# Softmax weights transposed by DMA without normalising them, outputs multiplied by spread inverse row sums

## The chip, the cores and the metric

One of the eight cores of a Trainium2 chip runs the kernel, as one program in one launch. The metric is the device time in microseconds; lower is better. TensorE (PE) multiplies matrices into PSUM; VectorE (DVE), ScalarE (ACT) and GpSimd (POOL) work on tensors; SyncE (SP) issues the DMAs. Each engine has its own instruction stream, and they meet through semaphores.

## The reference

Two layers over x (2 x 256 tokens, 512 wide) and a context (2 x 512 x 512). The first has a product of fake-quantised matrices and a gated feed-forward part; the second has cross attention and a mixture of eight experts, one per token. The change is in the cross attention, with 32 query heads of 128 columns on 8 key/value heads, for each of the two batches:

```python
q = (hidden_states @ q_proj_w.T).reshape(B, Q, NUM_HEADS, HEAD_DIM).transpose(0, 2, 1, 3)
k = (cross_attention_states @ k_proj_w.T).reshape(B, KV, NUM_KV_HEADS, HEAD_DIM).transpose(0, 2, 1, 3)
v = (cross_attention_states @ v_proj_w.T).reshape(B, KV, NUM_KV_HEADS, HEAD_DIM).transpose(0, 2, 1, 3)
q = rmsnorm(q, q_norm_w)
k = jnp.repeat(k, n_rep, axis=1)
v = jnp.repeat(v, n_rep, axis=1)
k = rmsnorm(k, k_norm_w)
scores = jnp.einsum('bhqd,bhkd->bhqk', q, k) * scale + attention_mask
```

What follows is the softmax of the scores, its product with v, and a projection by `o_proj_w`, added to the input. 256 queries meet 512 keys per head.

## The kernel before

The kernel is written engine by engine, with the order of each engine's instructions set by hand and semaphores between them. Each f32 value that enters a matmul is split into a high and a low f16 part, and the helper `three` does three matmuls (high-high, high-low, low-high) for each product. Its matmul line, L1274, thus stands for nearly all matmuls. The stages follow one another: keys, quantised product, values, feed-forward, queries, attention, output projection (`o_step`), experts.

The attention stage has 16 groups g, one per key/value head and batch, and in each eight units u: four query heads times two tiles of 128 queries, k = 8g + u being the unit's number. A unit's scores are a 128x512 tile (queries on partitions, keys along the row). A pair is four units, that is two heads of 256 queries; the product with the values is made per pair, in four steps of 128 keys, as a 128x512 tile with the head's columns on partitions.

In the order of one unit the engines do this:

- TensorE (`attend` at L1458) multiplies the scores of unit u into bank u % 4, does one of four steps of the values' product of an earlier pair (bank 6 or 7), and transposes the weights of an earlier unit by four f32 transposes of 128x128 (L1484, banks 4 and 5).
- VectorE (`attend` at L1103) takes a reciprocal of an earlier row sum (L1109), subtracts the low part of the transposed weights (L1122), adds the mask to the scores and takes their minimum of the negated row (L1128).
- ScalarE (`attend` at L694) copies the transposed weights' high part out of PSUM (L706) and does the exponential with its row sum (L711), whose accumulator is read by an instruction of its own.
- GpSimd (`normalise`, L456) multiplies the exponentials by the inverse row sum, in query layout.

Once per pair ScalarE cuts the high part of the outputs (`o_hi_part`, L691) and VectorE the low part (`o_lo_part`, L1099), into the place of the queries already used. ScalarE does it behind the exponential of u = 0 and u = 4, VectorE behind the minimum of u = 1 and u = 5:

```python
                if u == 0 and not (isinstance(g, int) and g < 2):
                    o_hi_part(g - 2, 1)
                if u == 1 and not (isinstance(g, int) and g < 2):
                    o_lo_part(g - 2, 1)
```

`xn` has four slots of 128x512 f32 for the exponentials. In the query stage before, the same kind of work runs another way: ScalarE and VectorE normalise the queries (L503, L816), VectorE writes their high part (L1051), GpSimd subtracts for the low part (L448), and SP issues a DMA transpose of both parts together, 128x1024 f16 in SBUF (`turn_q`, L366). SP also loads the stream of weights by `load_item` (L329), 1 MB an item, into a ring of two slots; ScalarE (L483) and VectorE (L786) cut each item into its parts.

## Time and profile before

| what | value |
|---|---|
| median of 3 runs | 675.53 us (674.9 to 676.16) |
| the profiled execution | 675.21 us |
| its span, first to last instruction | 673.4 us |
| mean granted clock of TensorE | 0.986 of full |
| TensorE, VectorE, ScalarE, GpSimd busy | 635.2, 488.3, 409.3, 246.2 us |

The times of single instructions in the rows come from the profiled execution. Busy time is the union of an engine's instructions, and matmuls are pipelined, so that a busy TensorE need not be at its peak. In the timeline neighbours on an engine overlap: the distance of two starts is what one costs the engine when it doesn't wait. A note in square brackets says how long the engine was idle before and who ended that. The chain of waits goes back from the last instruction, at each step to what released it.

### The profile page before, as it was taken

How to read it: one execution, taken by the hardware profiler on the slowest of the kernel's cores; microseconds unless marked ns; L12 is line 12 of the kernel's file. 1: busy time of each engine (PE TensorE's matmuls, PEld its weight loads, DVE VectorE, ACT ScalarE, POOL GpSimd, SP SyncE). 2: the span in 40 equal slices, each digit the busy share in tenths (PEclk: the TensorE clock that was granted, in tenths of full speed). 3: DMA queues.
4: the chain of work that ended last, by engine and by line, in shares of the span. 5: the costliest groups of instructions: out<-in, count | busy, mean ns of one | idle time of the engine just before them, and what ended most of it. 6: DMA issues, size and time to landing. Idle time of an engine off the chain costs nothing.

```text
span 673.4 us, 12136 instructions
## 1 busy us (share of the span) xinstructions
PE 635.2 (94%) x3282; PEld 326.5 (48%) x3282; DVE 488.3 (73%) x1114; ACT 409.3 (61%) x1115; POOL 246.2 (37%) x203
## 2 busy tenths in 40 slices
PE   3979999999998999979999999999999999995997
PEld 1435544444443444435666666666666444443443
DVE  4896885567677787877888888888888545377433
ACT  4756445555554687777888888888888435342201
POOL 0390014354400555556565666556565000003000
PEclk9998999999999999998999999999999999997999
DMA  6921103345310598782000000000000354510001
GB/s 214 422 88 62 64 0 113 123 168 196 136 62 1 133 185 222 195 199 67 2 0 0 0 0 0 0 0 0 0 0 0 147 229 157 237 63 0 1 1 63
DMA packets 44428, 59.79 MB, mean 89 GB/s; under 512 B 35176, under 2 KB 35304, under 8 KB 40560
## 3 DMA queue, kind: packets, MB, share of 16 engines
q1 hardware_dynamic: 44400, 59.45, 27.6%
q8 instruction: 14, 0.23, 0.1%
q14 instruction: 14, 0.11, 0.1%
HBM read 50.00 MB, written 1.05 MB: 76 GB/s over the span
## 4 chain that ended last, share of the span: by engine, by line
PE 68%; issue 14%; DVE 8%; POOL 6%; ACT 2%; DMA 1%; POOLq 0%; SPq 0%; DVEq 0%; ACTq 0%
PE bank L1274 55%; PE bank L1484 8%; POOL arena L448 5%; PE bank L1573 1%; DMA arena<-in_stream 1%; PE bank L1607 1%; DVE arena L939 1%; POOL arena L458 1%; DVE arena L859 1%; DVE arena L796 1%; ACT arena L503 1%; DVE arena L816 1%; DVE ln_st L790 1%; PE bank L1292 1%; DVE arena L824 0%
## 5 line engine op out<-in xcount | busy, mean ns | idle before, releaser
L1274 PE MATMUL bank<-arena 128*128 128x512 f16 (+1 forms) x2448 | 560.8, 382 | 21.5 <-DVE arena L835 10.2
L1274 PEld LDWEIGHTS bank<-arena 128*128 128x128 f16 (+1 forms) x2448 | 239.0, 98 | 284.0 <-issue 14.5
L458 POOL TENSOR_TENSOR arena<-arena,inv_p 128x512 f32<-128x512 f32 x128 | 133.2, 1042 | 86.6 <-DVE inv_p L1109 86.5
L1122 DVE SCALAR_TENSOR_TENSOR arena<-bank,arena 128x512 f16<-128x512 f32 x128 | 87.9, 687 | 28.5 <-PE bank L1274 14.2
L786 DVE SCALAR_TENSOR_TENSOR arena<-arena 128x512 f16<-128x512 f32 (+1 forms) x104 | 72.4, 750 | 38.3 <-ACT arena L483 38.3
L706 ACT ACTIVATE arena<-bank 128x512 f16<-128x512 f32 x128 | 76.4, 597 | 38.3 <-PE bank L1484 38.2
L711 ACT ACTIVATE arena<-arena,nmax 128x512 f32<-128x512 f32 x128 | 91.9, 718 | 2.5 <-DVE nmax L1128 1.7
L1128 DVE CUSTOM_DVE_ANT_0 arena<-bank,arena 128x512 f32<-128x512 f32 x128 | 87.2, 681 | 0.8 <-POOL arena L448 0.8
L483 ACT ACTIVATE arena<-arena 128x512 f16<-128x512 f32 (+1 forms) x104 | 57.7, 617 | 42.7 <-PE bank L1274 38.2
L1484 PE MATMUL bank<-ident,arena 128*128 128x128 f32 x512 | 77.6, 274 | 3.3 <-POOL arena L458 3.3
L1484 PEld LDWEIGHTS bank<-ident,arena 128*128 128x128 f32 x512 | 64.1, 142 | 29.5 <-POOL arena L458 5.0
L448 POOL TENSOR_TENSOR arena<-arena 128x512 f16<-128x512 f32 x32 | 45.1, 1409 | 66.5 <-DVE arena L1051 66.5
L503 ACT ACTIVATE bank<-bank 128x128 f32<-128x128 f32 x128 | 33.7, 264 | 16.8 <-PE bank L1274 16.3
L428 POOL TENSOR_TENSOR arena<-arena 128x1024 f32<-128x1024 f32 x11 | 25.9, 2358 | 49.0 <-ACT arena L585 49.0
L816 DVE SCALAR_TENSOR_TENSOR arena<-bank,inv_rms 128x512 f32<-128x512 f32 x48 | 33.2, 692 | 3.3 <-DVE inv_rms L810 0.3
L468 POOL MEMSET arena<- 128x2048 f32 x1 | 1.8, 1805 | 88.7 <-PE bank L1274 88.7
L423 POOL TENSOR_TENSOR arena<-arena 128x512 f32<-128x512 f32 x11 | 14.0, 1274 | 50.6 <-ACT arena L590 50.6
L503 ACT ACTIVATE arena<-bank 128x128 f32<-128x128 f32 x64 | 16.8, 276 | 16.9 <-PE bank L1274 16.9
L711 ACT ACTIVATION_READ_ACCUMULATOR arena<-arena,nmax 128x1 f32 x128 | 24.6, 192 | 0.0
L810 DVE RECIPROCAL inv_rms<-rms 128x4 f32<-128x4 f32 x48 | 8.4, 174 | 21.6 <-ACT rms L507 21.3
L503 ACT ACTIVATION_READ_ACCUMULATOR bank<-bank 128x1 f32 x128 | 24.0, 187 | 0.0
L1257 DVE SCALAR_TENSOR_TENSOR arena<-bank,arena 128x512 f32 (+1 forms) x11 | 8.3, 751 | 21.0 <-PE bank L1274 21.0
(147 smaller groups left out, 496.7 us busy)
## 6 DMA issues: line engine op xcount, KB each, us to landing
arena<-in_stream SPq DMA_DIRECT2D x28, 1024.0 KB, 5.1
arena<-in_ffn_scale SPq DMA_DIRECT2D x11, 768.0 KB, 4.7
arena<-in_ffn_int SPq DMA_DIRECT2D x11, 512.0 KB, 3.3
arena<-in_stream SPq DMA_DIRECT2D x8, 256.0 KB, 6.8
arena<-in_nat SPq DMA_DIRECT2D x2, 1024.0 KB, 10.0
arena<-in_x SPq DMA_DIRECT2D x1, 1024.0 KB, 6.9
out<-arena SPq DMA_DIRECT2D x4, 256.0 KB, 2.2
arena<-in_mask SPq DMA_DIRECT2D x1, 512.0 KB, 3.4
```

What stands on the lines that cost most here:

```text
L448: nc.gpsimd.tensor_tensor(q_nat[t][:, D:2 * D], xn[:, t % 2, :], q_nat[t][:, 0:D], ALU.subtract).then_inc(q_cut_lo, 1)
L458: nc.gpsimd.tensor_tensor(xn[:, u % 4, :], xn[:, u % 4, :], inv_p[:, u % 4:u % 4 + 1].broadcast_to([P, S2]), ALU.mult).then_inc(p_ready, 1)
L483: nc.scalar.activation(target[:, p, :], chunks(ring[:, par, :])[:, p, :], ACT.Copy, scale=scale).then_inc(cut_hi, 1)
L503: nc.scalar.activation(square[:, h * HD:(h + 1) * HD], source[:, h * HD:(h + 1) * HD], ACT.Square, scale=1.0 / W_SCALE, accum_out=sumsq[:, ...
L706: nc.scalar.activation(pT_hi[pair][:, :, h * S + qt * P:h * S + (qt + 1) * P], bank[4 + w % 2][:].rearrange("p (k n) -> p k n", k=KT), ACT ...
L711: nc.scalar.activation(xn[:, u % 4, :], xn[:, u % 4, :], ACT.Exp, bias=nmax[:, u % 4:u % 4 + 1], scale=-1.0, accum_out=psum_p[:, u % 4:u % ...
L786: nc.vector.scalar_tensor_tensor(lo[:, p, :], chunks(ring[:, par, :])[:, p, :], scale, hi[:, p, :], ALU.mult, ALU.subtract).then_inc(cut_l ...
L816: nc.vector.scalar_tensor_tensor(unit[:, par, :].rearrange("p (h n) -> p h n", h=REP), source[:].rearrange("p (h n) -> p h n", h=REP), 1.0 ...
L1122: nc.vector.scalar_tensor_tensor(pT_lo[pair][:, :, cols], bank[4 + w % 2][:].rearrange("p (k n) -> p k n", k=KT), P_SCALE, pT_hi[pair][:, ...
L1128: nc.vector.tensor_tensor_reduce(xn[:, u % 4, :], bank[u % 4][:], mask[:, u % 2, :], -1.0, BIG, ALU.add, ALU.min, nmax[:, u % 4:u % 4 + 1] ...
L1274: mm = nc.tensor.matmul(out_ap, w, m, start=start and n == 0, stop=stop and n == 3 * len(pairs) - 1, skip_group_check=True)
L1484: mm = nc.tensor.transpose(bank[4 + w % 2][:, c * P:(c + 1) * P], xn[:, w % 4, c * P:(c + 1) * P], ident[:])
```

## The change

The exponentials are no longer normalised and no longer transposed by TensorE. The exponential's bias gets the logarithm of 1024 added (a reduction on VectorE of two columns, the minimum and the constant, into `lift`), so that the weights come scaled. ScalarE copies the exponential to f16 as the high part, in query layout, behind its exponential (`p_hi_part`); GpSimd subtracts for the low part (`p_lo_part`); SP issues a DMA transpose of both parts (`turn_p`), which takes the place of TensorE's transposes, ScalarE's copies out of PSUM and VectorE's subtractions. Four row sums at a time are inverted (`invert`); TensorE transposes each column of them, broadcast to 128x128, so that each inverse stands on all partitions (`spread_sums`), ScalarE copies that to SBUF (`spread_copy`), and VectorE multiplies the outputs by it in PSUM (`o_scale`) ahead of their cut. The values' product of a pair comes four units later than before. The cuts of the outputs stand elsewhere: `o_hi_part` behind the exponential of u % 4 = 1, `o_lo_part` ahead of the minimum of u % 4 = 2. VectorE's and SP's loops over g are written out. The transposed weights and the f16 tiles take the ring's place and others, so that the loads of the next ring items stand behind the stage, `o_cut(1, 1)` too. Three small tiles and `ident_b` move.

```diff
-        pT_hi = [at(188 + 8 * s, KT * 512, F16).rearrange("p (k n) -> p k n", k=KT) for s in range(2)]
-        pT_lo = [at(192 + 8 * s, KT * 512, F16).rearrange("p (k n) -> p k n", k=KT) for s in range(2)]
+        p_nat = [at(kib, 2 * S2, F16) for kib in (96, 98, 100, 102, 112, 114, 116, 118)]
+        pT = [at(kib, 2 * KT * 512, F16).rearrange("p (x n) -> p x n", x=2 * KT) for kib in (88, 188, 196, 16)]
...
+            def turn_p(g, par, u):
+                if u % 4 == 0:
+                    wait(sp, pv_done, 2 * g + u // 4 - 3)
+                sp.wait_ge(p_lo, 8 * g + u + 1)
+                sp.dma_start_transpose(pT[2 * par + u // 4][:, :, (u % 4) * P:(u % 4 + 1) * P], p_nat[u]).then_inc(
+                    p_landed[u], 16)
+            sp.wait_ge(cut_lo, C * (WO + 1))
+            for g in range(G):
+                for u in range(8):
+                    turn_p(g, g % 2, u)
+            for u in range(4):
+                sp.wait_ge(p_landed[u], 16 * G)
+            load_item(WO + 1, 1)
+            sp.wait_ge(pv_done, 2 * G - 3)
+            load_item(WO + 2, 0)
...
-            def normalise(k, u):
-                pool.wait_ge(inverted, k + 1)
-                nc.gpsimd.tensor_tensor(xn[:, u % 4, :], xn[:, u % 4, :],
-                                        inv_p[:, u % 4:u % 4 + 1].broadcast_to([P, S2]),
-                                        ALU.mult).then_inc(p_ready, 1)
+            def p_lo_part(k, u):
+                pool.wait_ge(p_hi, k + 1)
+                nc.gpsimd.tensor_tensor(p_nat[u][:, S2:2 * S2], xn[:, (u + 2) % 4, :], p_nat[u][:, 0:S2],
+                                        ALU.subtract).then_inc(p_lo, 1)
             with pool.Fori(0, G) as g:
                 for u in range(8):
-                    normalise(8 * g + u, u)
+                    p_lo_part(8 * g + u, u)
...
             def o_hi_part(g, pair):
-                act.wait_ge(pv_done, 2 * g + pair + 1)
+                act.wait_ge(o_scaled, 2 * g + pair + 1)
                 nc.scalar.activation(q_part(g, 0, pair * 512, 512), bank[6 + pair][:], ACT.Copy,
-                                     scale=O_SCALE / P_SCALE).then_inc(o_hi, 1)
+                                     scale=O_SCALE).then_inc(o_hi, 1)
+            def p_hi_part(g, u):
+                act.wait_ge(exped, 8 * g + u + 1)
+                wait(act, p_landed[u], 16 * g)
+                if isinstance(g, int) and g == 0:
+                    if u < 4:
+                        act.wait_ge(cut_lo, C * WO)
+                    else:
+                        act.wait_ge(q_landed[u - 4], 16 * KV)
+                nc.scalar.activation(p_nat[u][:, 0:S2], xn[:, (u + 2) % 4, :], ACT.Copy).then_inc(p_hi, 1)
+            def spread_copy(g, pair):
+                act.wait_ge(spread, 2 * g + pair + 1)
+                wait(act, o_scaled, 2 * g + pair)
+                nc.scalar.activation(inv_row[:], bank[4 + pair][:], ACT.Copy).then_inc(spread_out, 1)
             def attend(g, u):
                 k = 8 * g + u
...
+                if u:
+                    p_hi_part(g, u - 1)
+                elif not (isinstance(g, int) and g == 0):
+                    p_hi_part(g - 1, 7)
+                act.wait_ge(lifted, k + 1)
+                nc.scalar.activation(xn[:, (u + 2) % 4, :], xn[:, (u + 2) % 4, :], ACT.Exp, bias=lift[:, u % 4:u % 4 + 1],
+                                     scale=-1.0, accum_out=psum_p[:, u:u + 1]).then_inc(exped, 1)
+                if u % 4 == 1 and not (isinstance(g, int) and g < 2):
+                    o_hi_part(g - 2, u // 4)
+                if u == 2 and not (isinstance(g, int) and g < 2):
+                    spread_copy(g - 2, 1)
+                if u == 6 and not (isinstance(g, int) and g == 0):
+                    spread_copy(g - 1, 0)
+            for g in range(2):
+                for u in range(8):
+                    attend(g, u)
             with act.Fori(2, G) as g:
                 for u in range(8):
                     attend(g, u)
-            for u in range(8):
-                attend(G, u)
-                if u >= C:
-                    o_cut(1, 1, [u - C])
-            o_hi_part(G - 1, 1)
+            p_hi_part(G - 1, 7)
+            o_hi_part(G - 2, 0)
+            for g, pair in ((G - 2, 1), (G - 1, 0), (G - 1, 1)):
+                spread_copy(g, pair)
+                o_hi_part(g, pair)
+            for u in range(4, 8):
+                act.wait_ge(p_landed[u], 16 * G)
+            o_cut(1, 1)
...
+            def o_scale(g, pair):
+                dve.wait_ge(pv_done, 2 * g + pair + 1)
+                dve.wait_ge(spread_out, 2 * g + pair + 1)
+                nc.vector.tensor_tensor(bank[6 + pair][:], bank[6 + pair][:], inv_row[:],
+                                        ALU.mult).then_inc(o_scaled, 1)
             def o_lo_part(g, pair):
                 dve.wait_ge(o_hi, 2 * g + pair + 1)
                 nc.vector.scalar_tensor_tensor(q_part(g, 1, pair * 512, 512), bank[6 + pair][:],
-                                               O_SCALE / P_SCALE, q_part(g, 0, pair * 512, 512), ALU.mult,
+                                               O_SCALE, q_part(g, 0, pair * 512, 512), ALU.mult,
                                                ALU.subtract).then_inc(o_lo, 1)
+            def invert(g, pair):
+                dve.wait_ge(exped, 8 * g + 4 * pair + 4)
+                wait(dve, spread, 2 * g + pair - 1)
+                nc.vector.reciprocal(inv_p[:, 4 * pair:4 * pair + 4], psum_p[:, 4 * pair:4 * pair + 4]).then_inc(
+                    inverted, 1)
             def attend(g, u):
                 k = 8 * g + u
...
+                first = isinstance(g, int) and g == 0
+                if u % 4 == 0 and not (isinstance(g, int) and g < 2):
+                    o_scale(g - 2, u // 4)
+                if u % 4 == 2 and not (isinstance(g, int) and g < 2):
+                    o_lo_part(g - 2, u // 4)
+                if u == 5:
+                    invert(g, 0)
+                if u == 1 and not first:
+                    invert(g - 1, 1)
+                dve.wait_ge(scored, k + 1)
+                wait(dve, p_lo, k - 3)
+                if first and u == 0:
+                    dve.wait_ge(mask_loaded, 16)
+                if first and u in (2, 3):
+                    dve.wait_ge(q_cut_lo, T * KV - 3 + u)
+                nc.vector.tensor_tensor_reduce(xn[:, (u + 2) % 4, :], bank[u % 4][:], mask[:, u % 2, :], -1.0, BIG,
+                                               ALU.add, ALU.min, nmax[:, u % 4, 0:1]).then_inc(masked, 1)
+                dve.wait_ge(masked, k + 1)
+                nc.vector.tensor_reduce(lift[:, u % 4:u % 4 + 1], nmax[:, u % 4, :], AX.X, ALU.add).then_inc(lifted, 1)
+            for g in range(G):
                 for u in range(8):
                     attend(g, u)
-            for u in range(8):
-                attend(G, u)
-                if u >= C:
-                    o_cut(1, 1, [u - C])
+            o_scale(G - 2, 0)
+            invert(G - 1, 1)
+            o_lo_part(G - 2, 0)
+            o_scale(G - 2, 1)
+            o_lo_part(G - 2, 1)
+            o_scale(G - 1, 0)
+            o_lo_part(G - 1, 0)
+            o_scale(G - 1, 1)
             o_lo_part(G - 1, 1)
+            o_cut(1, 1)
...
+            def score(g, u):
+                wait(pe, masked, 8 * g + u - 3)
+                at_ = u // 2 * S + u % 2 * P
+                three(bank[u % 4][:], [((q_part(g, 0, at_, P), q_part(g, 1, at_, P)),
+                                        (kT_flat[0][:, bass.ds(g * S2, S2)],
+                                         kT_flat[1][:, bass.ds(g * S2, S2)]))]).then_inc(scored, 1)
+            def values(g, par, pair, c):
+                turned = pT[2 * par + pair]
+                if c == 0:
+                    for u in range(4 * pair, 4 * pair + 4):
+                        pe.wait_ge(p_landed[u], 16 * (g + 1))
+                    wait(pe, o_lo, 2 * g + pair - 1)
+                off = g * S2 + c * P
+                mm = three(bank[6 + pair][:], [((v_flat[0][:, bass.ds(off, P)], v_flat[1][:, bass.ds(off, P)]),
+                                                (turned[:, c, :], turned[:, KT + c, :]))],
+                           start=(c == 0), stop=(c == KT - 1))
+                if c == KT - 1:
+                    mm.then_inc(pv_done, 1)
+            def spread_sums(g, pair):
+                pe.wait_ge(inverted, 2 * g + pair + 1)
+                wait(pe, spread_out, 2 * g + pair - 1)
+                for j in range(4):
+                    u = 4 * pair + j
+                    mm = nc.tensor.transpose(bank[4 + pair][:, j * P:(j + 1) * P],
+                                             inv_p[:, u:u + 1].broadcast_to([P, P]), ident[:])
+                mm.then_inc(spread, 1)
+            def attend(g, par, u):
+                score(g, u)
+                if u == 2 and not (isinstance(g, int) and g == 0):
+                    spread_sums(g - 1, 0)
+                if u == 6 and not (isinstance(g, int) and g == 0):
+                    spread_sums(g - 1, 1)
+                if u >= 4 and not (isinstance(g, int) and g == 0):
+                    values(g - 1, 1 - par, 0, u - 4)
+                if u < 4 and not (isinstance(g, int) and g < 2):
+                    values(g - 2, par, 1, u)
             for t in range(T):
                 pe.wait_ge(q_landed[t], 16)
             for u in range(8):
                 if u < 4:
                     pe.wait_ge(n_unit, 16 + T * KV - 3 + u)
-                attend(0, u)
+                attend(0, 0, u)
             for u in range(8):
-                attend(1, u)
+                attend(1, 1, u)
             for t in range(T):
                 pe.wait_ge(q_landed[t], 16 * KV)
-            with pe.Fori(2, G) as g:
-                for u in range(8):
-                    attend(g, u)
-            for u in range(8):
-                attend(G, u)
+            with pe.Fori(1, G // 2) as m:
+                for par in range(2):
+                    for u in range(8):
+                        attend(2 * m + par, par, u)
+            for g, pair in ((G - 2, 1), (G - 1, 0), (G - 1, 1)):
+                if g == G - 1:
+                    spread_sums(g, pair)
+                for c in range(KT):
+                    values(g, g % 2, pair, c)
```

## Rows read from the trace of the kernel before

**Rows 1.** The page: its parts 1, 4, 5 and 6

```profile
PE 635.2 (94%) x3282; PEld 326.5 (48%) x3282; DVE 488.3 (73%) x1114; ACT 409.3 (61%) x1115; POOL 246.2 (37%) x203
...
PE bank L1274 55%; PE bank L1484 8%; POOL arena L448 5%; PE bank L1573 1%; DMA arena<-in_stream 1%; PE bank L1607 1%; DVE arena L939 1%; POOL arena L458 1%; DVE arena L859 1%; DVE arena L796 1%; ACT arena L503 1%; DVE arena L816 1%; DVE ln_st L790 1%; PE bank L1292 1%; DVE arena L824 0%
...
L483 ACT ACTIVATE arena<-arena 128x512 f16<-128x512 f32 (+1 forms) x104 | 57.7, 617 | 42.7 <-PE bank L1274 38.2
...
arena<-in_stream SPq DMA_DIRECT2D x28, 1024.0 KB, 5.1
```

**Rows 2.** The chain in order of time: start, us, what

```profile
310.20 1.29 PE bank L1274 x6
...
516.27 1.29 PE bank L1274 x6
522.78 83.05 PE bank L1274 x384
```

**Rows 3.** The timeline, start of the stage: start, us, engine, line, operation, [idle before]

```profile
299.48 0.68 DVE L1128 CUSTOM_DVE_ANT_0 arena<-bank,arena 128x512 f32<-128x512 f32 x1
...
300.21 0.72 ACT L711 ACTIVATE arena<-arena,nmax 128x512 f32<-128x512 f32 x1 [0.53 <-DVE nmax L1128]
...
301.68 0.72 ACT L711 ACTIVATE arena<-arena,nmax 128x512 f32<-128x512 f32 x1 [0.66 <-DVE nmax L1128]
...
302.31 0.19 ACT L711 ACTIVATION_READ_ACCUMULATOR arena<-arena,nmax 128x1 f32 x1
```

**Rows 4.** The timeline, middle of the stage, ScalarE and VectorE

```profile
416.37 0.71 ACT L711 ACTIVATE arena<-arena,nmax 128x512 f32<-128x512 f32 x1
...
417.07 0.59 ACT L691 ACTIVATE arena<-bank 128x512 f32 x1
...
417.60 0.60 ACT L706 ACTIVATE arena<-bank 128x512 f16<-128x512 f32 x1
...
417.92 0.69 DVE L1099 SCALAR_TENSOR_TENSOR arena<-bank,arena 128x512 f32 x1
418.10 0.71 ACT L711 ACTIVATE arena<-arena,nmax 128x512 f32<-128x512 f32 x1
...
418.52 0.15 DVE L1109 RECIPROCAL inv_p<-psum_p 128x1 f32<-128x1 f32 x1
```

**Rows 5.** The timeline, four copies out of SBUF

```profile
522.55 2.18 ACT L483 ACTIVATE arena<-arena 128x512 f16<-128x512 f32 x4
```

**Rows 6.** The timeline, ScalarE in the query stage

```profile
256.21 0.19 ACT L503 ACTIVATION_READ_ACCUMULATOR bank<-bank 128x1 f32 x1
256.43 0.30 ACT L507 ACTIVATE rms<-sumsq,eps_q 128x4 f32<-128x4 f32 x1
```

**Rows 7.** The timeline, a wait of VectorE for ScalarE in the loop

```profile
414.22 0.60 ACT L706 ACTIVATE arena<-bank 128x512 f16<-128x512 f32 x1 [0.34 <-PE bank L1484]
...
414.95 0.69 DVE L1122 SCALAR_TENSOR_TENSOR arena<-bank,arena 128x512 f16<-128x512 f32 x1 [0.44 <-ACT arena L706]
```

**Rows 8.** The timeline, a small reduction

```profile
617.54 0.19 DVE L1183 TENSOR_REDUCE top<-lg 128x4 f32<-128x32 f32 x1
```

**Rows 9.** GpSimd's subtraction: the timeline, then its line: ns min/median/max

```profile
299.64 1.16 POOL L448 TENSOR_TENSOR arena<-arena 128x512 f16<-128x512 f32 x1 [1.44 <-DVE arena L1051]
...
L448 POOL TENSOR_TENSOR arena<-arena x32: 1154/1536/1614, 219.2 to 299.6; 128x512 f16<-128x512 f32 x32
```

**Rows 10.** The line of SP's transposes: ns min/median/max, and the landing

```profile
L366 SPq DMA_TRANSPOSE arena<-arena x32: 1231/1240/1937, 220.4 to 300.9; - x32
...
DMA to landing us min/median/max: 3.0/3.3/6.2
```

**Rows 11.** The timeline, the last exponential

```profile
518.53 0.71 ACT L711 ACTIVATE arena<-arena,nmax 128x512 f32<-128x512 f32 x1
```

**Rows 12.** The timeline, then a window: PE busy, ..., PEclk, DMA share, GB/s

```profile
302.89 0.55 PE L1484 MATMUL bank<-ident,arena 128*128 128x128 f32 x3 [2.91 <-POOL arena L458]
...
304.00:305.00 1.00, 1.00 (x5) 0.52 (x3) 0.06 (x1) 0.96 (x3) 0.83 (x1) 0.50 0.72 221
```

124 lines of the change are left out of this document (23 added, 101 removed).

## The prediction

> **What bounds the kernel now.** I read the page first: TensorE is busy for 94% of the span and the chain of waits gives 55% of itself to the matmul helper and 8% to the line of the transposes that the change removes [rows 1]. The chain in order of time says how: from 310.20 to 516.27 us it is one pattern, six matmuls in 1.29 us, then a piece of the transpose line, 119 times [rows 2]. (516.27 - 310.20) / 119 = 1.73 us per unit, and 1.73 - 1.29 = 0.44 us of it are the four f32 transposes. A unit is one (group, head, query tile) softmax block; there are 16 x 8 = 128. The stage runs from the first exponential at 300.21 [rows 3] to the output projection at 522.78 [rows 2]. After that a single piece of 83.05 us is TensorE alone.
>
> Then the other engines in that stage. ScalarE does an exponential in 0.70 us start to start and a copy out of PSUM in 0.50 to 0.53 [rows 4], so 0.70 + 0.50 + 0.53/4 = 1.33 us per unit; it has 0.4 us to spare. Neighbours overlap (the 0.71 and 0.60 of the rows overstate the pitch), so below I add starts, not durations.
>
> **The change, part by part.** TensorE loses 512 transposes and gets 128 (four per four units): 1.29 + 0.44/4 = 1.40 us per unit. Were it still the bound, the stage would lose 128 x 0.33 = 42 us. So the question is who is late next.
>
> ScalarE per four units: four exponentials (0.70), four copies from SBUF to f16 for the high part in place of those out of PSUM (four such copies at 522.55 take 2.18 in all, one alone 0.62 [rows 1]: (2.18 - 0.62)/3 = 0.52 apart [rows 5]), one copy of the spread sums (not there before; nearest rows are the PSUM copies, 0.50 to 0.53, I take 0.52) and one `o_hi_part` (0.53). But the new copy of a unit waits for its own exponential, and usually stands right behind it. The exponential's accumulator read ends 302.31 + 0.19 - 301.68 = 0.82 after its start [rows 3]. A self-wait costs 0.03 at the least (256.21 + 0.19 to 256.43 [rows 6]); in the loops a wait across engines takes up to 0.13 (414.22 + 0.60 to 414.95 [rows 7]). So exponential to its copy is 0.85 to 0.95; I take 0.90, in the middle. Where the spread copy or `o_hi_part` stands between, it is 0.70. ScalarE alone would need, per four units, 2 x (0.90 + 0.52) + 2 x (0.70 + 0.52 + 0.52) = 6.32 us, 1.58 per unit.
>
> VectorE per unit: the masked minimum (next operation 0.60 later, result out at 0.69 [rows 3]) and a tiny new reduction that waits for it. A reduction of 128x32 takes 0.19 [rows 8], and 0.03 is a self-wait as above: +0.22 from scores to exponential, about 0.13 more of VectorE's time. The 128 subtractions of the low part (0.69 each, as the row of 417.92 [rows 4]) leave for GpSimd; per four units a multiplication of outputs (nearest row: 0.69), `o_lo_part` (0.69) and one reciprocal come. About 0.8 + 0.4 = 1.2 us per unit: not the bound by its sum.
>
> GpSimd did one multiplication per unit and does now f32 less f16 to f16. That is the operation of L448, 1.15 to 1.61 us [rows 9]. 1.16 is the value beside VectorE operations with one operand in PSUM, as at 299.64 [rows 9] beside the masked minimum of 299.48 [rows 3], and all large ones of the new loop are of that kind; either end, with 0.05 of wait, is under 1.73.
>
> SP: 128 transposes of a 128x1024 f16 tile, one per unit. In the stage before, such an issue held SP for 1.23 to 1.94 us, 1.24 in the median, and landed after 3.3 [rows 10]. At 1.24 this fits; a values matmul reads its tile at least nine units after its score, so 3.3 us of landing are hidden. The only large load in that stretch, of one ring item, moves behind the stage; its cover is told under the tail.
>
> **The term that decides.** `o_hi_part` on ScalarE now stands behind the exponential of u%4==1; `o_lo_part` on VectorE stands ahead of the masked minimum of u%4==2, and waits for it. VectorE runs its instructions in the program's order, so the minimum of unit 2, its reduction and the exponential of unit 2 all wait for ScalarE to have done exponential 1 and `o_hi_part`. ScalarE has only one copy of 0.52 to fill that time. Before, the copy stood behind exponential 0 and the subtraction behind minimum 1, one unit of slack, and there the subtraction did not wait: the row of 417.92 has no idle time ahead of it [rows 4]. The gap, from the start of `o_hi_part`: 0.59 its duration, 0.03 wait, 0.60 from `o_lo_part` to the next VectorE start (417.92 to 418.52), 0.73 from minimum to exponential (299.48 to 300.21 [rows 3]), 0.22 reduction = 2.17 us. The rest of the four, from exponential 2 to the next `o_hi_part`: 0.70 + 0.52 + 0.52 + 0.90 + 0.52 + 0.90 + 0.52 + 0.70 = 5.28. Together 7.45 us per four units, 1.86 per unit, against 4 x 1.73 = 6.93. The transposes' gain is thus more than lost: TensorE idles for 7.45 - 5.60 us of each four units.
>
> **The sum.** First exponential 300.21 + 0.22 = 300.43. Groups 0 and 1 have no output work: 16 x 1.42 + 0.3 for one spread copy = 23.0, so unit 16 at 323.5 (before: 518.53 [rows 11] less 111 x 1.73 = 326.4, a gain of about 3). 27 periods of 7.45 = 201.2, and 1.42 + 2.87 + 1.74 = 6.0 for the last three steps: last exponential at 530.7. Before: 518.53 [rows 11]. +12.2.
>
> The tail: before, the projection starts 522.78 - 518.53 = 4.25 behind the last exponential. After, the last four heads' values need the last transposed tile: 0.90 + 0.62 copy, 0.03 + 1.16 GpSimd, 0.05 + 3.3 landing, 0.05 + 2.59 for twelve matmuls (twice 1.29) = 8.7. +4.5. The weights of the second projection step are loaded only then; they are wanted 83.05/8 = 10.4 us into the projection, and a load of that size lands in 5.1 us [rows 1], its cuts on ScalarE and VectorE add 2.2 and 0.7, behind `o_hi_part` and the output multiplication (1.3). That is 4.2 for the cuts after the start, so it is covered; if the cover were gone, 1 to 4 us. The cast of constants and the moved tiles cost nothing that a chain shows.
>
> +12.2 + 4.5 = 16.7 on a span of 673.4, with 1.8 around it (675.21 - 673.4): 691.9. The profiled execution is 0.3 under the median of 675.53, so 692.
>
> **Bounds of the terms.** The self-wait 0.85 to 0.95: 2 x 28 x 0.05 = 3 us either way. The handshake's waits (0.03 or 0.13 each, three of them): up to 28 x 0.3 = 8 upward. The reduction between 0.1 and 0.2: 2 to 3 us down. GpSimd's 1.54 in the tail: 0.4. So 686 to 703 for this case.
>
> **Rivals.** (B) The handshake is hidden and ScalarE's own work sets the pace: 6.32 per four units. Last exponential at 323.5 + 27 x 6.32 + 4.8 = 498.9, projection at 507.6: time 675.2 - 15.2 = 660. For it speaks that ScalarE's sum is all that a table of busy time shows, against it that both queues are in order and VectorE can't have done minimum 2 earlier. It decides if the subtraction starts without a wait behind it. This is the case of not slower. TensorE as the bound (1.40 per unit, about 640) needs ScalarE to drop under 5.6 per four, which its rows exclude.
>
> (C) SP's transposes set the pace. If each holds SP for the longest that the rows have, 1.94 [rows 10], plus 0.05: 4 x 1.99 = 7.96 per four, 28 x 0.51 = 14 more: 706. For it: 128 in a row, one behind another; against: the median was 1.24 with 1 MB loads between, which are gone here.
>
> (D) TensorE, now idle a quarter of the stage in pieces of up to some 2 us, falls to 1.2 GHz. The rows show it at 0.50 at 304 to 305, after 2.91 us without work [rows 12]. At half clock a unit costs 2.8 us, 11.2 per four; if every other period ran so, 28 x 1.9 = 53 more: 745. Against it: at 1.0 it has work for 5.6 of 7.45 us, and no pause as long as 2.91. The Trainium skill (TensorE: Matmul & The Clock Gate, "A second HAM failure mode: psum-queue depth-cycling") says that short idles between groups of matmuls, repeated each iteration, can make the clock swing between its two levels. By that rule D would be the case; no row read here shows such a swing, nor such pauses.
>
> **How the numbers follow.** Forecast 66%, B 15%, C 15%, D 4%. The time is that of the forecast, 692. The range leaves out B and D: 681 to 709 takes in the forecast's bounds with some microseconds for starts that add up otherwise, and C. B gives faster 0.14, with 0.02 for no change (within 0.2%, what a measurement of this kernel can tell), slower 0.84.
>
> **What would show it.** In the changed profile: `o_lo_part` with an idle time ahead of it put down to ScalarE's `o_hi_part`, 28 to 32 times, and the next exponential idle about 1.1 us for VectorE's reduction; a period of 7.3 to 7.7 us; TensorE 75 to 80% busy in the stage at clock 1.0. Wrong is it if the exponentials run at an even 1.58 us (B), if values matmuls wait for DMA in the middle of the stage (C), or if the granted clock there is under 1 (D). The tail is right if 8 to 9.5 us lie between the last exponential and the projection.

## The result

The changed kernel takes 687.39 us (median of 4 runs, 687.04 to 687.81), the one before 675.85 (4 runs, 674.9 to 676.83): a ratio of 1.0167, with a 95% interval of 1.0147 to 1.0188. It is 11.5 us slower. The forecast was 692 us, range 681 to 709.

| what | before | after |
|---|---|---|
| the profiled execution | 675.21 us | 687.63 us |
| its span | 673.4 us | 685.6 us |
| mean granted clock of TensorE | 0.986 | 0.983 |
| last exponential starts | 518.53 | 527.41 |
| the last pair's values begin on TensorE | 522.78 | 533.57 |

The page after, the lines that answer to [rows 1]: busy times, and the costliest groups (busy time, mean ns of one, then the idle time just before them and what ended it):

```profile
PE 602.7 (88%) x2897; PEld 279.8 (41%) x2898; DVE 443.5 (65%) x1051; ACT 425.7 (62%) x1147; POOL 261.3 (38%) x203
...
L483 POOL TENSOR_TENSOR arena<-arena 128x512 f16<-128x512 f32 x128 | 148.3, 1159 | 81.3 <-ACT arena L726 81.3
L740 ACT ACTIVATE arena<-arena,lift 128x512 f32<-128x512 f32 x128 | 91.1, 712 | 29.7 <-DVE lift L1169 29.7
...
L1139 DVE SCALAR_TENSOR_TENSOR arena<-bank,arena 128x512 f16<-128x512 f32 x32 | 22.1, 692 | 58.6 <-ACT arena L715 58.6
```

TensorE was busy for 94% of the span and is now at 88%, with 32.5 us less work in 12 us more time. 58.6 us of idle time on VectorE now stand ahead of the 32 subtractions of L1139 (`o_lo_part`), every one waiting for L715 (`o_hi_part`). ScalarE's exponential, L740, waits 29.7 us for the new reduction.

The waits over 330 to 520 us (the steady part of the stage), as line waited for, us in total, times, longest:

```profile
DVE arena L1139 <- ACT arena L715: 51.6, 26, 2.1
PE bank L1311 <- DVE arena L1139: 39.8, 25, 1.8
ACT arena L740 <- DVE lift L1169: 26.9, 26, 1.0
```

26 times VectorE stands at L1139 for ScalarE and 26 times the exponential stands for VectorE's reduction: one pair of waits to each four units. The middle line was not foreseen. TensorE too waits at the head of a pair's values, because they go into the bank that the subtraction still reads.

One such period in the timeline, ScalarE and VectorE (start, duration, engine, line, in brackets the idle time ahead and its cause):

```profile
419.63 0.71 ACT L740 ACTIVATE arena<-arena,lift 128x512 f32<-128x512 f32 x1
...
420.33 0.58 ACT L715 ACTIVATE arena<-bank 128x512 f32 x1
420.81 0.62 ACT L726 ACTIVATE arena<-arena 128x512 f16<-128x512 f32 x1
420.94 0.69 DVE L1139 SCALAR_TENSOR_TENSOR arena<-bank,arena 128x512 f16<-128x512 f32 x1 [1.94 <-ACT arena L715]
...
421.55 0.68 DVE L1166 CUSTOM_DVE_ANT_0 arena<-bank,arena 128x512 f32<-128x512 f32 x1
...
422.27 0.15 DVE L1169 TENSOR_REDUCE lift<-nmax 128x1 f32<-128x2 f32 x1
...
422.46 0.72 ACT L740 ACTIVATE arena<-arena,lift 128x512 f32<-128x512 f32 x1 [1.03 <-DVE lift L1169]
...
423.19 0.57 ACT L731 ACTIVATE inv_row<-bank 128x512 f32<-128x512 f32 x1
...
424.19 0.71 ACT L740 ACTIVATE arena<-arena,lift 128x512 f32<-128x512 f32 x1
...
425.10 0.63 ACT L726 ACTIVATE arena<-arena 128x512 f16<-128x512 f32 x1
...
425.64 0.71 ACT L740 ACTIVATE arena<-arena,lift 128x512 f32<-128x512 f32 x1
...
427.08 0.71 ACT L740 ACTIVATE arena<-arena,lift 128x512 f32<-128x512 f32 x1
...
427.79 0.57 ACT L715 ACTIVATE arena<-bank 128x512 f32 x1
```

Read it from the second line. ScalarE starts `o_hi_part` at 420.33. VectorE, idle for 1.94 us, starts `o_lo_part` 0.61 later, the masked minimum at 421.55, the reduction at 422.27, and the exponential starts at 422.46, having been idle for 1.03. In those 2.13 us ScalarE did one copy besides its cut. Exponential to exponential, this step costs 422.46 - 419.63 = 2.83 us. The others cost 1.73 (with the spread copy), 1.45 and 1.44. The next `o_hi_part` is at 427.79: 7.46 us for four units.

What stands before and after, in the windows (columns: stretch, us, busy time of PE, PEld, DVE, ACT and POOL with counts, granted clock, DMA share, GB/s):

```profile
330.00:520.00 190.00, 150.22 (x728) 71.18 (x727) 119.10 (x386) 159.41 (x361) 119.27 (x103) 1.00 0.76 143
617.00:644.10 27.10, 18.48 (x155) 9.99 (x152) 18.02 (x47) 8.64 (x17) 6.47 (x5) 0.75 0.00 1
```

### The profile page after: what moved, and what is told of

Its sections match the earlier page's. It is cut to its first block, busy times and chain, and to the rows that moved or that the text cites. A ratio compares the mean times of both kernels' runs of the same rounds, so it can differ in the third digit from the quotient of the medians.

```text
span 685.6 us, 11317 instructions
## 1 busy us (share of the span) xinstructions
PE 602.7 (88%) x2897; PEld 279.8 (41%) x2898; DVE 443.5 (65%) x1051; ACT 425.7 (62%) x1147; POOL 261.3 (38%) x203
## 4 chain that ended last, share of the span: by engine, by line
PE 52%; ACT 19%; issue 13%; DVE 13%; DMA 1%; ACTq 1%; SPq 0%; DVEq 0%
PE bank L1311 47%; ACT arena L740 12%; DVE arena L1166 3%; ACT arena L715 2%; ACT arena L726 2%; PE bank L1624 1%; DMA arena<-in_stream 1%; PE bank L1658 1%; DVE arena L849 1%; DVE lift L1169 1%; DVE arena L829 1%; DVE ln_st L823 1%; DVE arena L973 1%; PE bank L1321 1%; DVE arena L893 1%
## 5 line engine op out<-in xcount | busy, mean ns | idle before, releaser
L1311 PE MATMUL bank<-arena 128*128 128x512 f16 (+1 forms) x2448 | 553.1, 383 | 68.3 <-DVE arena L1139 44.5
L1311 PEld LDWEIGHTS bank<-arena 128*128 128x128 f16 (+1 forms) x2448 | 236.5, 98 | 363.2 <-issue 77.3
L483 POOL TENSOR_TENSOR arena<-arena 128x512 f16<-128x512 f32 x128 | 148.3, 1159 | 81.3 <-ACT arena L726 81.3
L740 ACT ACTIVATE arena<-arena,lift 128x512 f32<-128x512 f32 x128 | 91.1, 712 | 29.7 <-DVE lift L1169 29.7
L726 ACT ACTIVATE arena<-arena 128x512 f16<-128x512 f32 x128 | 80.0, 625 | 4.5
L507 ACT ACTIVATE arena<-arena 128x512 f16<-128x512 f32 (+1 forms) x104 | 57.7, 618 | 39.8 <-PE bank L1311 34.6
L473 POOL TENSOR_TENSOR arena<-arena 128x512 f16<-128x512 f32 x32 | 45.1, 1408 | 66.4 <-DVE arena L1085 66.4
L1139 DVE SCALAR_TENSOR_TENSOR arena<-bank,arena 128x512 f16<-128x512 f32 x32 | 22.1, 692 | 58.6 <-ACT arena L715 58.6
L1134 DVE TENSOR_TENSOR bank<-bank,inv_row 128x512 f32<-128x512 f32 x32 | 22.4, 700 | 20.3 <-ACT inv_row L731 18.0
L740 ACT ACTIVATION_READ_ACCUMULATOR arena<-arena,lift 128x1 f32 x128 | 24.1, 188 | 0.0
L1169 DVE TENSOR_REDUCE lift<-nmax 128x1 f32<-128x2 f32 x128 | 19.8, 155 | 4.4
## 6 DMA issues: line engine op xcount, KB each, us to landing
arena<-in_nat SPq DMA_DIRECT2D x2, 1024.0 KB, 10.2
```

The costliest lines, as they stand in the source:

```text
L473: nc.gpsimd.tensor_tensor(q_nat[t][:, D:2 * D], xn[:, t % 2, :], q_nat[t][:, 0:D], ALU.subtract).then_inc(q_cut_lo, 1)
L483: nc.gpsimd.tensor_tensor(p_nat[u][:, S2:2 * S2], xn[:, (u + 2) % 4, :], p_nat[u][:, 0:S2], ALU.subtract).then_inc(p_lo, 1)
L507: nc.scalar.activation(target[:, p, :], chunks(ring[:, par, :])[:, p, :], ACT.Copy, scale=scale).then_inc(cut_hi, 1)
L726: nc.scalar.activation(p_nat[u][:, 0:S2], xn[:, (u + 2) % 4, :], ACT.Copy).then_inc(p_hi, 1)
L740: nc.scalar.activation(xn[:, (u + 2) % 4, :], xn[:, (u + 2) % 4, :], ACT.Exp, bias=lift[:, u % 4:u % 4 + 1], scale=-1.0, accum_out=psum_p[ ...
L1169: nc.vector.tensor_reduce(lift[:, u % 4:u % 4 + 1], nmax[:, u % 4, :], AX.X, ALU.add).then_inc(lifted, 1)
```

## Experiments

Each kernel is timed in the same session as the kernel before; its ratio is to that. The period is the mean over units 16 to 124, from the starts of the exponentials. The theory was the one of the forecast: the pace is set by a round trip, from the exponential of one unit over ScalarE's `o_hi_part`, VectorE's `o_lo_part`, minimum and reduction to the next exponential. The rivals were ScalarE's plain amount of work, the lift reduction, and SP's transposes. The median of the kernel before lay between 674.84 and 676.7 us from session to session, so a difference of a microsecond or two between kernels of different sessions is not read as one of the kernels.

**One unit of slack on VectorE's side.** `o_lo_part` goes one unit later.

```diff
-                if u % 4 == 2 and not (isinstance(g, int) and g < 2):
+                if u % 4 == 3 and not (isinstance(g, int) and g < 2):
                     o_lo_part(g - 2, u // 4)
```

> The changed kernel with o_lo_part ahead of the minimum of u%4==3 instead of u%4==2. Handshake theory: the gap between exponentials 1 and 2 falls from 2.83 us to about 1.7 (0.70 + 0.48 + 0.52), the period from 7.37 to ScalarE's own 1.70 + 1.72 + 2 x 1.41 = 6.24 us, 28 x 1.13 = 32 us less: 656 us. Rival, another wait stands right behind it (VectorE for the spread copy, TensorE for the subtraction ahead of its values): period above 7, 675 to 687. Rival, the stage is held by transposes or GpSimd: no change, 687.

Measured: 655.17 us, ratio 0.9676 (0.9652 to 0.9701), with 676.7 for before in that session; the period is 6.225 us. The waits and the window over 330 to 500 us:

```profile
DVE arena L1139 <- ACT arena L715: 31.0, 28, 1.2
...
330.00:500.00 170.00, 156.78 (x760) 73.94 (x759) 125.49 (x404) 165.34 (x382) 126.06 (x109) 1.00 0.91 169
```

VectorE still waits 28 times at the subtraction, 31.0 us in all, but nothing that decides is queued behind it. ScalarE is busy for 165 of 170 us, and the exponentials stand 1.37 or 1.45 us apart, with 1.70 where another operation lies between. Nothing was taken out of any engine, and 32.2 us went: the place of one instruction is the cause of the slowdown. (7.374 - 6.225) x 27 = 31.0 of them are the periods. The transposes by DMA kept up with this faster pace as well.

**One unit of slack on ScalarE's side.** The same in the other queue: `o_hi_part` behind the exponential before.

```diff
-                if u % 4 == 1 and not (isinstance(g, int) and g < 2):
+                if u % 4 == 0 and not (isinstance(g, int) and g < 2):
                     o_hi_part(g - 2, u // 4)
```

> The changed kernel with o_hi_part on ScalarE behind the exponential of u%4==0 instead of u%4==1, all else as it is. Handshake theory: one unit of slack given from the other side does the same as moving the subtraction: period about 6.24 us, 656 us, with VectorE's subtraction where it was. Were it VectorE's place of the subtraction alone, or the time TensorE waits for it, that counts: nearer to 687 than to 656.

Measured: 654.49 us, ratio 0.9669 (0.9631 to 0.9707), period 6.183. It gives the same as the last one. So it isn't the one or the other queue that was overfull, but the distance of the two instructions. Both kernels are close to where rival B had put its pace, 6.32 per four units and 660 us.

**Without the lift.** The exponential takes the minimum itself as its bias, so that the weights are not scaled up by 1024.

```diff
-                act.wait_ge(lifted, k + 1)
+                act.wait_ge(masked, k + 1)
-                nc.scalar.activation(xn[:, (u + 2) % 4, :], xn[:, (u + 2) % 4, :], ACT.Exp, bias=lift[:, u % 4:u % 4 + 1],
+                nc.scalar.activation(xn[:, (u + 2) % 4, :], xn[:, (u + 2) % 4, :], ACT.Exp, bias=nmax[:, u % 4, 0:1],
...
-                dve.wait_ge(masked, k + 1)
-                nc.vector.tensor_reduce(lift[:, u % 4:u % 4 + 1], nmax[:, u % 4, :], AX.X, ALU.add).then_inc(lifted, 1)
```

> The changed kernel without the small reduction that adds log 1024 to the bias: the exponential takes the minimum itself as bias, so the weights are not scaled up. Handshake theory: minimum to exponential is on the chain once per four units and costs 0.27 us less, 28 x 0.27 = 8 us: 679.5 us. If ScalarE's or TensorE's sum of work set the pace, the reduction would be hidden: 687.

Measured: 681.97 us, ratio 1.0077 (1.0053 to 1.0102), period 7.177. The same place in its timeline, with the subtraction, the minimum and the exponential:

```profile
419.58 0.69 DVE L1139 SCALAR_TENSOR_TENSOR arena<-bank,arena 128x512 f16<-128x512 f32 x1 [2.40 <-ACT arena L715]
...
420.19 0.68 DVE L1166 CUSTOM_DVE_ANT_0 arena<-bank,arena 128x512 f32<-128x512 f32 x1
...
420.91 0.72 ACT L740 ACTIVATE arena<-arena,nmax 128x512 f32<-128x512 f32 x1 [0.84 <-DVE nmax L1166]
```

From minimum to exponential it is 0.72 us here and 0.91 in the changed kernel: the reduction is on the round trip and costs 0.19, not the 0.27 I expected of this run, and not anything elsewhere. 28 x 0.19 = 5.3 of the 5.4 us that went. The kernel is slower than before without it too, so it is a part of the price and not the cause.

**The kernel before with half of its transposes.** From group 2 on only two of the four f32 transposes are made; half of the tile of weights is then stale. This asks what the removed work is worth by itself.

```diff
-                    for c in range(KT):
+                    for c in range(KT if isinstance(g, int) and g < 2 else KT // 2):
                         mm = nc.tensor.transpose(bank[4 + w % 2][:, c * P:(c + 1) * P],
```

> The kernel before with two of the four f32 transposes of a unit left out from group 2 on (half of each weights tile is stale). If TensorE alone sets the pace there, each transpose is worth 0.11 us: 112 units x 0.22 = 24 us less, 651 us, period 1.51. If ScalarE (1.33) or VectorE (about 1.5 with its waits) comes in before that: 655 to 665. If the transposes were hidden: 675.5.

Measured: 660.92 us, ratio 0.9761 (0.9736 to 0.9786), period 6.419. The old kernel was bound by TensorE, and with two transposes (0.22 us of TensorE's time) fewer in each unit 15.8 us come back, where the expectation for TensorE alone has 24. A unit got shorter by (6.924 - 6.419) / 4 = 0.13 us. Its timeline, at the cut of the outputs:

```profile
423.53 0.57 ACT L691 ACTIVATE arena<-bank 128x512 f32 x1
...
424.37 0.69 DVE L1099 SCALAR_TENSOR_TENSOR arena<-bank,arena 128x512 f32 x1 [0.32 <-ACT arena L691]
...
426.36 0.72 ACT L711 ACTIVATE arena<-arena,nmax 128x512 f32<-128x512 f32 x1 [0.58 <-DVE nmax L1128]
```

The old kernel has the same handshake (L691 to L1099), with a unit of slack. At 1.73 us per unit that was enough and VectorE did not wait there [rows 4]; at 1.6 it is idle for 0.32 us ahead of L1099, and the exponential behind the next minimum waits 0.58. So the slack was wide enough only for the old pace. Not all of the 0.32 is ScalarE's lateness: L691 ends at 424.10, only 0.06 us after VectorE's last work, and behind the semaphore two register instructions of VectorE's loop, of 0.10 and 0.04 us, still run before L1099 starts at 424.37. (The changed kernel has this loop of VectorE written out; there `o_lo_part` starts 0.03 us after `o_hi_part` has ended.) The lateness reaches TensorE in the same turn: GpSimd, behind the reciprocal, starts at 425.21 after 1.24 us idle, and the weight loads of the next transposes start at 426.30 after 0.53. The other ScalarE and VectorE waits of this kernel were not taken apart, and I can't say what share of the missing 10 us this one makes.

**The copy behind the next exponential.** The first experiment, and besides `p_hi_part` of a unit stands behind the exponential of the next, so that ScalarE need not wait for its own accumulator read (0.84 or 0.91 us from exponential to copy).

```diff
-                if u:
-                    p_hi_part(g, u - 1)
-                elif not (isinstance(g, int) and g == 0):
-                    p_hi_part(g - 1, 7)
                 act.wait_ge(lifted, k + 1)
                 nc.scalar.activation(xn[:, (u + 2) % 4, :], xn[:, (u + 2) % 4, :], ACT.Exp, bias=lift[:, u % 4:u % 4 + 1],
                                      scale=-1.0, accum_out=psum_p[:, u:u + 1]).then_inc(exped, 1)
+                if u:
+                    p_hi_part(g, u - 1)
+                elif not (isinstance(g, int) and g == 0):
+                    p_hi_part(g - 1, 7)
                 if u % 4 == 1 and not (isinstance(g, int) and g < 2):
                     o_hi_part(g - 2, u // 4)
```

> The kernel of e1 with ScalarE's copy of unit u-1 behind the exponential of unit u, so that it doesn't wait for the exponential just ahead of it. If ScalarE's own queue sets the pace of 6.22 us in e1, self-wait included, the two steps of 1.37 to 1.45 per period become 1.22: 28 x 0.38 = 10.6 us less, 644.5 us, period 5.85. If the weights' later arrival at GpSimd and SP counts, or VectorE, which waits for GpSimd four units later: no gain, 655. If TensorE's 5.6 comes in: 640 to 645.

Measured: 658.08 us, ratio 0.9748 (0.9726 to 0.9771), with 675.3 for before; period 6.376. This expectation missed by 13.6 us, and the kernel is slower than the one that it builds on. Its timeline:

```profile
420.24 0.58 ACT L731 ACTIVATE inv_row<-bank 128x512 f32<-128x512 f32 x1
...
420.92 0.70 DVE L1134 TENSOR_TENSOR bank<-bank,inv_row 128x512 f32<-128x512 f32 x1 [0.29 <-ACT inv_row L731]
...
421.52 0.68 DVE L1166 CUSTOM_DVE_ANT_0 arena<-bank,arena 128x512 f32<-128x512 f32 x1
...
422.44 0.72 ACT L736 ACTIVATE arena<-arena,lift 128x512 f32<-128x512 f32 x1 [0.40 <-DVE lift L1169]
```

The copy now stands ahead of the spread copy (L731), so the spread copy comes later behind its exponential. VectorE's output multiplication (L1134) waits for it, the minimum stands behind that, and the exponential waits for the reduction. It is the same shape of round trip as in the changed kernel, through another pair of instructions. I had added up ScalarE's queue and not followed what it hands over. This is read from the timeline; the kernel with the spread copy one unit earlier, below, tests it for the next one.

**The high part on VectorE.** The last kernel, with `o_hi_part` made by VectorE, at the head of u % 4 = 1 (that is, behind the minimum of u % 4 = 0, as the expectation has it), and `o_lo_part` at 3. ScalarE's calls of `o_hi_part` go, in the loop and behind it, and VectorE gets its own:

```diff
-                if u % 4 == 1 and not (isinstance(g, int) and g < 2):
-                    o_hi_part(g - 2, u // 4)
...
+            def o_hi_part(g, pair):
+                dve.wait_ge(o_scaled, 2 * g + pair + 1)
+                nc.vector.tensor_scalar(q_part(g, 0, pair * 512, 512), bank[6 + pair][:], O_SCALE, None,
+                                        ALU.mult).then_inc(o_hi, 1)
...
+                if u % 4 == 1 and not (isinstance(g, int) and g < 2):
+                    o_hi_part(g - 2, u // 4)
```

> The kernel of e3 with the high part of the outputs cut by VectorE (behind minimum u%4==0, low part at u%4==3), so that no wait between ScalarE and VectorE is left but that for the spread sums. ScalarE has 5.35 us per four units, VectorE 4 x 0.86 + 4 x 0.61 = 5.4 with its reciprocal, TensorE 5.6: period 5.6 and 638 us if TensorE sets the pace; if VectorE's queue with its self-wait does: 5.8 to 6.0, 644 to 649. SP issues a transpose in 1.23 us: if SP or the transposes set the pace, 5.2 to 6 and values matmuls idle for DMA.

Measured: 650.61 us, ratio 0.964 (0.9619 to 0.9661), period 6.122. A quarter of a copy per unit less on ScalarE, and the pace is, by the waits, still held by the spread copy:

```profile
422.12 0.58 ACT L731 ACTIVATE inv_row<-bank 128x512 f32<-128x512 f32 x1
...
422.79 0.70 DVE L1130 TENSOR_TENSOR bank<-bank,inv_row 128x512 f32<-128x512 f32 x1 [0.93 <-ACT inv_row L731]
...
424.31 0.72 ACT L736 ACTIVATE arena<-arena,lift 128x512 f32<-128x512 f32 x1 [0.40 <-DVE lift L1172]
```

VectorE stands 0.93 us ahead of the output multiplication, the exponential 0.40 ahead of its own start.

**The spread copy one unit earlier.** As the last one, with `spread_copy` behind the exponential of u % 4 = 1 in place of 2.

```diff
-                if u == 2 and not (isinstance(g, int) and g < 2):
+                if u == 1 and not (isinstance(g, int) and g < 2):
                     spread_copy(g - 2, 1)
-                if u == 6 and not (isinstance(g, int) and g == 0):
+                if u == 5 and not (isinstance(g, int) and g == 0):
                     spread_copy(g - 1, 0)
```

> The kernel of e4 with ScalarE's spread_copy behind the exponential of u%4==1 instead of u%4==2. In e4 VectorE idles 0.9 us per period for that copy, and the exponential of u%4==0 then idles 0.4 us for VectorE: the same kind of handshake. If it is what holds the period of e4 at 6.12 us: TensorE's 5.6 to 5.7 follows, 28 x 0.45 = 12.6 less, 638 us. If GpSimd, or VectorE's wait for it, holds it: no change, 650.6.

Measured: 638.51 us, ratio 0.9455 (0.9428 to 0.9482), with 674.84 for before; period 5.586. The waits and the window over 330 to 480 us:

```profile
DVE arena L1169 <- PE bank L1312: 6.1, 25, 0.2
...
330.00:480.00 150.00, 149.99 (x749) 74.90 (x748) 136.18 (x425) 146.30 (x347) 124.50 (x108) 1.00 1.03 190
```

TensorE is the bound again, 149.99 of 150 us at the full clock, and the largest wait that is left on VectorE is for TensorE. So it was the spread copy that held the last kernel at 6.12; for the kernel with 6.38 it stays what its timeline reads like. 5.586 per four units is the forecast's 4 x 1.40 = 5.60 for TensorE alone. ScalarE, busy for 146 of 150 us, is close behind. This kernel is 36 us faster than the one before and 49 faster than the changed one, with the same transposes, the same GpSimd work and the same lift.

**Is it the slack of the subtraction that did it there?** The last kernel, with `o_lo_part` back at u % 4 = 2, where the change has it.

```diff
-                if u % 4 == 3 and not (isinstance(g, int) and g < 2):
+                if u % 4 == 2 and not (isinstance(g, int) and g < 2):
                     o_lo_part(g - 2, u // 4)
```

> The kernel of e7 with the subtraction of the outputs' low part ahead of the minimum of u%4==2 again; its high part is VectorE's own now, so no other engine is waited for, and TensorE, which waits for it ahead of a pair's values, gets it one unit sooner. If TensorE's wait for the subtraction (0.4 us per period in e4) is on the path: 28 x 0.1 to 0.4 = 3 to 10 us under e7. If not: the same as e7 within 1 us. The place of the subtraction alone, without ScalarE behind it, does no harm.

Measured: 638.63 us, ratio 0.9454 (0.9415 to 0.9492), period 5.612. The subtraction's place alone costs nothing once its high part comes from the same queue. It cost 32 us only as the second half of a handshake.

## Why the prediction was right, and where its sizes were off

The round trip was forecast as it came, and the time lies in the range; of the terms the tail was mis-sized, and the loop and its start somewhat too large.

| term | forecast | measured |
|---|---|---|
| first exponential | 300.43 | 300.06 |
| exponential of unit 16 | 323.5 | 322.40 |
| four units | 7.45 | 7.374 |
| last exponential | 530.7 | 527.41 |
| from it to the last pair's values | 6.1 | 6.16 |
| added to the tail | 4.5 | 1.91 |
| added in the experts' stage | 0 | 1.48 |

The exponentials named in the table, in the timeline of the changed kernel (the first, that of unit 16, and the last):

```profile
300.06 0.72 ACT L740 ACTIVATE arena<-arena,lift 128x512 f32<-128x512 f32 x1 [0.72 <-DVE lift L1169]
...
322.40 0.71 ACT L740 ACTIVATE arena<-arena,lift 128x512 f32<-128x512 f32 x1
...
527.41 0.71 ACT L740 ACTIVATE arena<-arena,lift 128x512 f32<-128x512 f32 x1
```

**The handshake.** The gap from one exponential to the next around it was forecast at 0.70 + 2.17 = 2.87 us and is 2.83. The 28 to 32 waits at `o_lo_part` are 32, the wait of the exponential for the reduction, forecast at about 1.1 us, is 1.03 at most, and the period of 7.374 lies in the 7.3 to 7.7 that was to show it. Its parts: `o_hi_part` to `o_lo_part` 0.61 (0.62 forecast), then 0.61 (0.60) to the minimum, then 0.91 (0.95) to the exponential. The first two experiments show by themselves that this round trip, and no amount of work, makes the difference.

**Self-wait.** I took 0.90 from exponential to its own copy, between bounds of 0.85 and 0.95. The rows have 0.91 (424.19 to 425.10 above) in some periods and 0.84 in others: the periods of successive pairs alternate between 7.46 and 7.29 us, and two self-waits of 0.08 less make the 0.16. The mean is thus 0.87 to 0.88 (what makes the difference stands in the last section); with the 0.04 of the gap that makes a period 0.08 shorter than forecast, 2.1 us over 27. The rest of the 3.3 us at the last exponential is 1.1 at unit 16 (16 units took 22.34 and not 23.0, and the first began 0.4 earlier) and 0.1 at the end.

**The lift.** Forecast at 0.22 on the path. It is 0.91 less 0.73 [rows 3] = 0.18 between the two kernels and 0.19 by the run without it. The bound below, 0.1 to 0.2, held it.

**The tail.** This is the step that failed. The forecast took 522.78 [rows 2] as the start of the projection, 4.25 behind the last exponential, and compared it with its own 8.7 for the changed kernel, which ends with the last pair's twelve matmuls. But the piece at 522.78 begins with these twelve. The timeline of the kernel before shows what ended TensorE's wait there, the last subtraction of transposed weights:

```profile
522.04 0.69 DVE L1122 SCALAR_TENSOR_TENSOR arena<-bank,arena 128x512 f16<-128x512 f32 x1 [0.29 <-ACT arena L706]
...
522.78 0.39 PE L1274 MATMUL bank<-arena 128*128 128x512 f16 x1 [0.77 <-DVE arena L1122]
```

The chain after: the values of the pair before the last, the last pair's values with the projection, and pieces of the stage behind it:

```profile
530.24 2.75 PE bank L1311 x12
533.57 83.04 PE bank L1311 x384
617.04 1.30 PE bank L1311 x6
...
632.90 9.52 PE bank L1624 x32
...
644.18 28.66 PE bank L1311 x132
```

The same of the kernel before:

```profile
606.27 1.29 PE bank L1274 x6
...
622.13 8.07 PE bank L1573 x32
631.93 28.66 PE bank L1274 x132
```

Like with like, the values start 6.16 us behind the last exponential (my chain to that point adds up to 6.1) and 4.25 before. That is 1.91 more and not 4.5: the working counted 2.59, the twelve matmuls, on one side only. Its own sign, 8 to 9.5 us from the last exponential to the projection, holds (6.16 + 2.59 = 8.75) and could not show this. Nor does 6.16 for 6.1 show by itself that the last tile's way decides. Along that way the exponential starts at 527.41, the copy at 528.25, GpSimd at 528.96 and SP's transpose at 530.14, with a landing 3.1 to 3.3 us after the issue for the last three; but TensorE had work of its own until 533.42, the values of the pair before and the transposes of the last sums, and the chain of waits runs over these. Both ways end within some 0.1 us of each other, which the forecast did not say. The piece of 83.04 is as long as the one before with 83.05, so the late load of the second step's weights is covered, as forecast.

**What was not in the sum.** From 606.27 to 631.93 before is 25.66 us, from 617.04 to 644.18 after is 27.14: 1.48 more, in the stage of the experts, which the change does not touch. 1.45 of it lies in one run of 32 matmuls with the same shapes in both kernels, 8.07 us before and 9.52 after (L1573 and L1624 in the two chains above). The window over it in the kernel before, to be set beside the second line of the window after:

```profile
606.30:631.90 25.60, 16.95 (x154) 9.65 (x152) 17.95 (x47) 8.66 (x17) 6.48 (x5) 0.80 0.00 1
```

The granted clock is 0.80 over 25.6 us and 0.75 over 27.1. With 1.00 and 0.50 as its two levels these are 10.2 and 13.6 us at 1.2 GHz: 3.3 us more, in which half the work gets done, some 1.6 us. The other traces show that it isn't the change: in this stage the stretch at 0.50 lasts 10.2 us in the kernel before and in four of the eight experiments (the one with slack on ScalarE's side, the one without the lift, and the last two), and 13.6 us in the changed kernel and in the other four, the kernel before with half of its transposes among them. So 1.48 belongs to the two profiled executions. Executions of one kernel differ in the same way: in the sessions of the experiments the kernel before took 674.1 to 674.8 us where its mean granted clock was 0.986 or 0.987, and 676.2 to 678.1 where it was 0.979. 8.88 for the last exponential, 1.91 and 1.48 make 12.3, against 12.2 for the spans and 11.5 for the medians. The forecast was near the measurement partly because this unforeseen term hid a part of two that were too large; that part is luck.

**The rivals.** (B), ScalarE's own work as the pace, did not come, as its condition said: the subtraction did not start without a wait behind it. Its pace was sound and stands in the first two experiments, 6.22 and 6.18 for 6.32. Its time of 660 has the same 2.59 of the tail on one side only; without them it is 657.4, where 655.2 and 654.5 were measured. What followed (B) in the text, that TensorE can't be the bound because ScalarE has 6.32 per four units, was true of that order of instructions only. With `o_hi_part` on VectorE, the copies behind the next exponential and the spread copy one unit earlier it became the bound at 5.59. (C), SP's transposes: in the changed kernel they hold SP for 1.23 us at the median (1.24 in [rows 10]), and of the values matmuls only the very first, at 310.92, waits for a DMA, 0.95 us. How the fastest kernel fared with one transpose per 1.40 us is shown by its line of the transposes (ns min/median/max, TensorE's waits for it, the landing):

```profile
L393 SPq DMA_TRANSPOSE arena<-arena x128: 1232/1330/1634, 304.9 to 480.8; - x128
...
  PE bank L1312: 3.9, 2
...
DMA to landing us min/median/max: 3.2/3.4/4.9
```

Each held SP for 1.33 us in the median and landed after 3.4, and TensorE waited for two of them: for the first values of the stage (1.61 us, until 313.09) and for the last (2.29, until 484.35), where nothing else is left to do.

(D), the clock: the window of 330 to 520 us above has TensorE busy for 150.22 of 190 us, which is 79% (75 to 80 forecast), at a granted clock of 1.00. All of the idle 39.8 us is the wait of TensorE for L1139 in the waits above, 25 pieces of 1.8 us at most. But just outside this window the clock did fall twice, for 3.4 us each, to 0.50 (the lower of its two levels, 1.2 GHz):

```profile
327.30:330.60 3.30, 3.30 (x11) 1.49 (x10) 2.54 (x10) 3.24 (x10) 1.82 (x2) 0.50 0.58 110
525.30:528.60 3.30, 3.30 (x10) 1.10 (x8) 2.02 (x8) 2.87 (x7) 1.61 (x2) 0.50 0.85 164
```

These two come behind the two longest waits of TensorE for L1139, 2.30 us until 326.11 and 2.05 until 525.01. Neither moved an exponential: the steps from one to the next are there what they are in the other turns, for TensorE has the time to spare. And the first experiment has a wait of 2.29 us at the same place with no fall behind it, so a pause of this length does not always bring one. (D) had its price from every other period at the lower level; that did not come. The rule of the Trainium skill that was weighed for (D) (TensorE: Matmul & The Clock Gate, "A second HAM failure mode: psum-queue depth-cycling") is not borne out by the 25 repeated pauses of up to 1.8 us, behind none of which the clock fell.

**GpSimd** took 1159 ns for each subtraction, the low value of [rows 9], as forecast; that it is the operand in PSUM of its neighbours on VectorE which makes it so fits all 128 but was not varied in a run. It waits for ScalarE and sets nothing.

## What to carry to other kernels

Where two in-order queues hand a tile to each other, write down for each handover which unit's work stands ahead of it in the one queue and behind it in the other. If the producer stands behind unit n and the consumer ahead of unit n + 1, the whole chain from one to the other is a step of the loop (2.83 us here), while every busy table shows slack; one unit of distance took 32 us out with no work removed. And when a pace gets faster, go through the other handovers again, for each has its own pace from which it decides (the spread copy's came up in two kernels here, and the old kernel's own once its transposes were halved). When two traces or a trace and a forecast are subtracted, take both at the same instruction: a piece of a chain may begin with work of the stage before.

## What the runs showed of the hardware that I had not expected

The wait of ScalarE for its own exponential is not one number. From exponential to copy it is 0.83 or 0.84 in some places of the loop and 0.91 or 0.92 in others, the same places in each turn (behind u = 3 and 4, and behind u = 7 and 0), and the period alternates with it. The chain of waits in the turn of the timeline above has a register instruction of ScalarE's own loop in the gap, at L309, the helper whose count depends on g:

```profile
425.02 0.04 ACTq L309
```

It stands in each of the 13 turns of units 20 to 123 between the accumulator read and the copy behind u = 7 and u = 0, and in none behind u = 3 and u = 4. So these 0.08 us go with an instruction of the loop, not with the exponential. No run took the instruction out.

TensorE's clock stayed at 1.00 from 331 to 520 us with a fifth of the time idle in pauses of up to 1.8 us. It fell to 0.50 for 3.4 us behind each of the two longer ones, and in a later stage for 10.2 us in five of the ten traces and 13.6 in the other five, with the same instructions there in all. A difference of 1.5 us in a stage that a change leaves alone is thus no sign that the change reached it.

DMA transposes within SBUF of 128x1024 f16 kept up at one per 1.40 us for 128 in a row, with 190 GB/s in all on the queues (the last column of its window). The landing grew by 0.1 us only against the slower pace of the changed kernel, 3.4 for 3.3.
